# Identity matmuls before the first tiles, branches exchanged, attention and its filler reordered, last output in halves

### What is the reference?

```python
x = x + attn(layernorm(x))          # 4 x 2048 x 2048, causal, 16 heads of 128
x = x + ffn(layernorm(x))           # hidden 5632
# attn: Q, K = (x @ W.T + b) * 128 ** -0.25;  V = x @ Wv.T + bv
#       softmax(Q @ K.T, causal) @ V, then @ Wo.T + bo
# ffn:  qlinear(silu(qlinear(x, gate)) * qlinear(x, up), down)
#       qlinear: W = (wq - 128) * scale, wq int32 of 0 to 255
```

### What does the change do?

Five things: (1) before the transposes of the first, third and fourth tile TensorE runs 40, 40 and 20 matmuls of 128x128 on the identity, into a PSUM bank that nobody reads then; the first 40 wait for the first tile of x. (2) In all five programs the branch tests for an odd core first, so that the odd cores' code stands first and the even cores' in the `Else`. (3) The filler of the heads 13 to 15 on odd cores is shared out over the slots by weights. (4) On even cores `pe_av` of the middle group runs right after S(k) and no longer behind the other group's at the slot's end; on both roles ScalarE empties projections that end early in a slot before the exponentials, others of the first part after the first exponential; the wait for all `av_ev` moves from before the output projection to its first use of chunk 14. (5) The last output tile is computed, scaled, added and stored in two halves of 256 columns.

```diff
-    def avs(self, k):
+    def avs(self, k, late):
...
-            if r == 0 and 0 <= h < H:
+            if r == 0 and 0 <= h < H and self.av_late[g] == late:
                 out.append((h, g))
...
-            for pos in range(npos):
+            share = self.spread.get(h, [1] * npos)
+            cuts = [int(len(units) * sum(share[:pos]) / sum(share) + 1e-6) for pos in range(len(share) + 1)]
+            for pos in range(len(share)):
                 k = h * self.ns + pos // 2
-                out[k][pos % 2] += units[pos * len(units) // npos:(pos + 1) * len(units) // npos]
+                out[k][pos % 2] += units[cuts[pos]:cuts[pos + 1]]
...
+    def first_ends(self, k):
+
+        out, n = [], 0
+        for f, piece in self.fb[k][0]:
+            n += NCH // self.cut
+            if piece == self.cut - 1 and n <= 8 and f[0] != "o":
+                out.append(f)
+        return out
...
+         av_late=[True, False, True],      # Role(first=0)
+         av_late=[True, True],             # Role(first=9)
...
+         spread={13: [.5, 1., 1., 1.1, 2.2, 1.2, 2., 1.2, 1.9, 1.2, 1.8, 1.2, 1.4, .9],
+                 14: [.5, 1., 1., 1.1, 2.2, 1.2, 2., 1.2, 1.9, 1.2, 1.8, 1.2, 1.4, .9],
+                 15: [.5, 1., 1., 1.1, 2.2, 1.3, 2.2, 1.3, 2.1, 1.3, 2., 1.3, 1.8, 1.2, 1., 1.1, .8]}),
...
+        def dve_d_half(v, r, m, half):
+            n = 4 * r.no - 1
+            dm = n // r.no
+            c0 = 256 * half
+            ps = ring(jm(r, 2 * NSL - 1, "M2") + 1 + n + half)[:, c0:c0 + 256]
+            x = m.xs[n % len(m.xs)][:, c0:c0 + 256]
+            v.wait_ge(d_mm, n + half + 1)
+            v.wait_ge(sdl[dm % 2], 16 * (dm // 2 + 1))
+            v.tensor_tensor(ps, ps, m.sd[dm % 2][:, c0:c0 + 256], ALU.mult).then_inc(d_sc, 1)
+            v.wait_ge(d_sc, n + half + 1)
+            v.wait_ge(xsl[n % len(m.xs)], 16 * (n // len(m.xs) + 1))
+            v.tensor_tensor(x, x, ps, ALU.add).then_inc(d_ev, 1)
...
+                if i == 0:
+                    for f in between:
+                        act_proj(a, r, m, f)
...
             for k in range(r.nslot + 2):
+                for h, g in r.avs(k, False):
+                    act_av(a, r, m, h, g)
+                early = r.first_ends(k)
+                middle = [f for f in r.ends(k, 0) if f[0] != "o" and f not in early]
+                for f in early:
+                    act_proj(a, r, m, f)
                 if k < r.nslot:
-                    act_exp(a, r, m, k)
-                for f in r.ends(k, 0) + r.ends(k, 1):
-                    if f[0] != "o":
-                        act_proj(a, r, m, f)
-                for h, g in r.avs(k):
+                    act_exp(a, r, m, k, middle)
+                for f in ([] if k < r.nslot else middle) + [f for f in r.ends(k, 1) if f[0] != "o"]:
+                    act_proj(a, r, m, f)
+                for h, g in r.avs(k, True):
                     act_av(a, r, m, h, g)
...
+            def keep_busy(count):
+
+                for _ in range(count):
+                    t.matmul(bank(2)[:, 0:128], IDT.ap(), IDT.ap(), start=True, stop=True)
+
+            t.wait_ge(xl[0], 16)
+            keep_busy(40)
             pe_transpose_tile(t, m, 0)
...
+            keep_busy(40)
             pe_transpose_tile(t, m, 2)
...
+            keep_busy(20)
             pe_transpose_tile(t, m, 3)
...
                 if k < r.nslot:
                     pe_s(t, r, m, k)
+                for h, g in r.avs(k, False):
+                    pe_av(t, r, m, h, g)
                 for part in range(2):
...
-                for h, g in r.avs(k):
+                for h, g in r.avs(k, True):
                     pe_av(t, r, m, h, g)
-            t.wait_ge(av_ev, len(r.avn))
...
-            for n in range(early, 4 * r.no):
+            for n in range(early, 4 * r.no - 1):
                 for p in range(4):
                     pe_d_part(t, r, m, n, p)
+            for half in range(2):
+                pe_d_half(t, r, m, half)
...
-            with t.If(t.partition_id() % 2 == 0):
+            with t.If(t.partition_id() % 2 == 1):
+                pe_share(t, ROLES[1], last)
+            with t.Else():
                 pe_share(t, ROLES[0], first)
-            with t.Else():
-                pe_share(t, ROLES[1], last)
```

More of the change, by code:

```diff
@@ L39 @@
     av_slot: list
+    av_late: list
     vshare: list
@@ L44 @@
     cut: int
+    spread: dict
     def __post_init__(self):
@@ L75, in __post_init__ @@
         for k in range(self.nslot + 2):
-            for f in self.avs(k):
+            for f in self.avs(k, False) + self.avs(k, True):
                 self.avn[f] = len(self.avn)
@@ L160 @@
              [("v", 0, 7), ("q", 0, 0), ("q", 0, 1), ("k", 0, 2), ("q", 0, 2), ("v", 0, 8)]],
-         hw=384, dparts=[0, 8, 18, 31, 44], cut=2),
+         hw=384, dparts=[0, 8, 18, 31, 44], cut=2, spread={}),
     Role(first=9, no=7, nt=16, kw=512, qw=448,
          qt=[[6], [5], [4], [3], [2], [1], [0]], groups=[[3, 4, 5, 6], [0, 1, 2]], av_slot=[7, 8],
+         av_late=[True, True],
          vshare=[4, 3, 3, 3, 3, 4, 4, 4, 4, 4, 4, 4, 4, 0, 0],
@@ L168 @@
              [("v", 0, 14), ("k", 0, 3), ("q", 0, 1), ("v", 0, 15)]],
-         hw=448, dparts=[0, 12, 22, 33, 44], cut=4),
+         hw=448, dparts=[0, 12, 22, 33, 44], cut=4,
+         spread={13: [.5, 1., 1., 1.1, 2.2, 1.2, 2., 1.2, 1.9, 1.2, 1.8, 1.2, 1.4, .9],
+                 14: [.5, 1., 1., 1.1, 2.2, 1.2, 2., 1.2, 1.9, 1.2, 1.8, 1.2, 1.4, .9],
+                 15: [.5, 1., 1., 1.1, 2.2, 1.3, 2.2, 1.3, 2.1, 1.3, 2., 1.3, 1.8, 1.2, 1., 1.1, .8]}),
 ]
@@ L446, in sp_share @@
                 load_x1(s, r, m, n)
-            for n in range(nd):
+            for n in range(nd - 1):
                 dm, tt = n // r.no, n % r.no
@@ L456, in sp_share @@
                     load_sd(s, m, dm + 2)
+            i = (nd - 1) % nx
+            for half in range(2):
+                c0 = 256 * half
+                s.wait_ge(d_ev, nd + half)
+                s.dma_start(out=y_out.ap()[(r.no - 1) * 128:r.own, 1536 + c0:1536 + c0 + 256],
+                            in_=m.xs[i][:, c0:c0 + 256]).then_inc(yst[i], 16)
             for i in range(nx):
-                s.wait_ge(yst[i], 16 * len(range(i, nd, nx)))
+                s.wait_ge(yst[i], 16 * (len(range(i, nd, nx)) + (i == (nd - 1) % nx)))
         def load_sd(s, m, dm):
@@ L852, in dve_share @@
                 dve_shift_wd(v, r, m, 0, p)
-            for n in range(4 * r.no):
+            for n in range(4 * r.no - 1):
                 dve_d(v, r, m, n)
@@ L857, in dve_share @@
                     dve_shift_wd(v, r, m, dm + 1, (tt + 1) // 2 if tt == 5 else tt - 1)
+            for half in range(2):
+                dve_d_half(v, r, m, half)
         def act_std(a, i):
@@ L888, in act_proj, with act_exp @@
                 a.activation(m.vt[h % 2][:, part * 512:(part + 1) * 512], src, AF.Identity).then_inc(pj_ev, 1)
-        def act_exp(a, r, m, k):
+        def act_exp(a, r, m, k, between):
             a.wait_ge(s_mx, r.tb[k + 1])
@@ L1136, in pe_o @@
             for c in range(c1, NCH):
+                if n == 0 and c == OH:
+                    t.wait_ge(av_ev, len(r.avn))
                 c0 = c * r.own + tt * 128
@@ L1232, in pe_slab, with pe_d_half @@
             pe_product(t, r, s, "M2", w.s52[:, 1024:2048], b11)
+        def pe_d_half(t, r, m, half):
+            n = 4 * r.no - 1
+            dm, tt = n // r.no, n % r.no
+            j = jm(r, 2 * NSL - 1, "M2") + 1 + n + half
+            c0 = 256 * half
+            pe_bank_wait(t, r, j)
+            for p in range(4):
+                t.wait_ge(wd_cv, 4 * dm + p + 1)
+                k0, k1 = r.dparts[p], r.dparts[p + 1]
+                for k in range(k0, k1):
+                    w0 = (k - k0) * 512 + c0
+                    mm = t.matmul(ring(j)[:, c0:c0 + 256], m.a[k][:, tt * 128:(tt + 1) * 128],
+                                  m.wd[dm % 2][p][:, w0:w0 + 256], start=(k == 0), stop=(k == NHT - 1))
+            mm.then_inc(d_mm, 1)
         def pe_d_part(t, r, m, n, p):
@@ L1323, in sp_program @@
             load_x(s, first, 1)
-            with s.If(s.partition_id() % 2 == 0):
+            with s.If(s.partition_id() % 2 == 1):
+                sp_share(s, ROLES[1], last)
+            with s.Else():
                 sp_share(s, ROLES[0], first)
-            with s.Else():
-                sp_share(s, ROLES[1], last)
         def pool_program(g):
             load_wv(g, first, 0)
-            with g.If(g.partition_id() % 2 == 0):
+            with g.If(g.partition_id() % 2 == 1):
+                pool_share(g, ROLES[1], last)
+            with g.Else():
                 pool_share(g, ROLES[0], first)
-            with g.Else():
-                pool_share(g, ROLES[1], last)
         def dve_program(v):
-            with v.If(v.partition_id() % 2 == 0):
+            with v.If(v.partition_id() % 2 == 1):
+                dve_share(v, ROLES[1], last)
+            with v.Else():
```

(14 more changed lines are left out.)

### What does the profiler show before the change?

The page is one execution under the profiler, slowest core; times in us unless marked ns, Lnnn a source line. Parts: engine busy times, 40 slices in busy tenths (PEclk is TensorE's granted clock), DMA queues, the critical chain, the costliest instruction groups (busy, mean ns, idle before and its releaser), DMA issues.

```text
span 1698.9 us, 25938 instructions; the slowest of 8 cores (1695.6 to 1698.9 us)
## 1 busy us (share of the span) xinstructions
PE 1649.3 (97%) x9504; PEld 847.1 (50%) x9504; DVE 996.4 (59%) x1391; ACT 603.5 (36%) x703; POOL 114.2 (7%) x165
## 2 busy tenths in 40 slices
PE   3999999999999999999899999999999999999998
PEld 1555555555555555555444545555555554444444
DVE  4735555555555555556646688888888886142211
ACT  1534444433333433334410445555555552000000
POOL 0000000000000000000051011110000000000000
PEclk9999999999999999999999999999999999999999
DMA  9624111140111310031483665555555565996720
GB/s 232 219 55 83 26 26 21 18 75 14 26 26 30 71 26 14 13 75 26 114 209 69 217 101 100 100 100 100 99 100 99 101 102 95 192 220 136 179 50 32
DMA packets 39347, 152.37 MB, mean 90 GB/s; under 512 B 4912, under 2 KB 4912, under 8 KB 33712
## 3 DMA queue, kind: packets, MB, share of 16 engines
q0 software_dynamic: 22608, 103.29, 34.8%
q1 hardware_dynamic: 16608, 47.33, 8.4%
HBM read 239.21 MB, written 14.68 MB: 149 GB/s over the span
## 4 chain that ended last, share of the span: by engine, by line
PE 92%; DVE 3%; issue 3%; ACT 1%; DMA 1%; SPq 1%; DVEq 0%; ACTq 0%
PE PS L1038 30%; PE PS L1205 26%; PE PS L1247 16%; PE PS L1114 5%; PE PS L1138 4%; PE PS L1080 4%; PE PS L1097 4%; DVE SM L619 2%; PE PS L1170 1%; PE PS L992 1%; ACT AR L895 1%; DMA AR<-x 1%; SPq L1324 0%; PE PS L1082 0%; PE PS L1055 0%
## 5 line engine op out<-in xcount | busy, mean ns | idle before, releaser
L1038 PE MATMUL PS<-AR 128*128 128x512 bf16 (+1 forms) x2560 | 580.7, 375 | 6.5 <-ACT AR L874 5.0
L1205 PE MATMUL PS<-AR 128*128 128x448 bf16 x2352 | 445.2, 352 | 1.5 <-DVE AR L840 1.2
L1038 PEld LDWEIGHTS PS<-AR 128*128 128x128 bf16 x2560 | 241.3, 98 | 256.0 <-issue 16.1
L1205 PEld LDWEIGHTS PS<-AR 128*128 128x128 bf16 x2352 | 230.0, 98 | 216.7 <-issue 2.3
L895 ACT ACTIVATE AR<-PS,SM 128x2048 bf16<-128x2048 f32 (+6 forms) x112 | 184.5, 1647 | 314.6 <-DVE SM L619 314.6
L619 DVE TENSOR_REDUCE SM<-PS 128x1 f32<-128x2048 f32 (+6 forms) x112 | 211.7, 1891 | 99.7 <-PE PS L1082 95.4
L1247 PE MATMUL PS<-AR 128*128 128x512 bf16 x1232 | 266.1, 379 | 0.0
L647 DVE COPY AR<-PS 128x1024 bf16<-128x1024 bf16 x224 | 132.1, 590 | 152.6 <-PE PS L1097 152.1
L1247 PEld LDWEIGHTS PS<-AR 128*128 128x128 bf16 x1232 | 120.5, 98 | 145.3
L947 ACT ACTIVATE AR<-AR,SM 128x2048 bf16<-128x2048 bf16 x82 | 159.2, 1991 | 0.0
L1097 PEld LDWEIGHTS PS<-IDT,AR 128*128 128x128 bf16 x1456 | 99.1, 98 | 57.5 <-issue 11.1
(11 more groups left out here) (71 smaller groups left out, 1090.9 us busy)
## 6 DMA issues: line engine op xcount, KB each, us to landing
AR<-wgp POOLq DMA_DIRECT2D x44, 512.0 KB, 6.8
AR<-wup POOLq DMA_DIRECT2D x44, 512.0 KB, 6.7
AR<-x SPq DMA_DIRECT2D x16, 1024.0 KB, 7.0
AR<-wdp POOLq DMA_DIRECT2D x8, 1408.0 KB, 29.8
AR<-wvp POOLq DMA_DIRECT2D x16, 512.0 KB, 9.4
AR<-wkp POOLq DMA_DIRECT2D x16, 512.0 KB, 5.0
AR<-wqp POOLq DMA_DIRECT2D x16, 512.0 KB, 5.4
AR<-wop POOLq DMA_DIRECT2D x4, 2048.0 KB, 13.8
```

The costliest lines, as they stand in the source:

```text
L1038: mm = t.matmul(out, lhs, rhs, start=(c == 0), stop=(c == NCH - 1))
L1205: mm = t.matmul(ring(j)[:, 0:r.hw], w[:, c * 128:(c + 1) * 128], h[:, c, :], start=(c == 0), stop=(c == 7))
```

### What were the times without the change?

| what | us |
|---|---|
| median of 3 runs | 1700.75 (1700.59 to 1700.95) |
| the profiled execution, its own time | 1700.49 |
| its span on the slowest core (core 5) | 1698.9 |
| span of even cores 0, 2, 4, 6 | 1697.7, 1696.2, 1695.6, 1697.0 |
| span of odd cores 1, 3, 5, 7 | 1698.0, 1698.9, 1698.9, 1697.7 |
| core 5 busy: TensorE / VectorE / ScalarE | 1649.3 (97%) / 996.4 (59%) / 603.5 (36%) |
| core 0, 100 to 300 us: TensorE busy | 188.23 of 200 |
| core 1, 100 to 300 us: TensorE busy | 198.20 of 200 |
| core 1, 820 to 840 and 840 to 860 us: TensorE busy | 17.52 and 15.73 of 20 |

### What was expected?

The prediction took TensorE to bound both roles, with the odd cores still ending last: 1.5 + 1.5 + 6 + 0.8 = about 10 us less, so 1700.8 - 10 = 1691 us, range 1686 to 1696.

### What happened to the run time?

The edit hardly moved the run time (+0.32%).

The changed kernel takes 1706.2 us (median of 8 executions) against 1701.0 us before. The ratio is 1.0032, 95% interval 1.0022 to 1.0042, so it is slower by about 5.4 us.

A forecast was written before the change was run, and what follows sets the result against it.

The forecast's parts named there:

- The end: End of the kernel, odd cores: VectorE's 0.69 us steps and the last store halve, 0.8 us less.
- The last heads: Last heads, odd cores: weighted filler and the moved wait take away some 6 us of TensorE's waits.
- The start: Start, odd cores: about 1.5 us from the exchanged branches and 1.5 us from identity matmuls bringing the full clock earlier.
- The attention order: Attention, even cores: the second product's 13.2 us of waits for bank 5 go; these cores end about 14 us earlier.

### Why was the prediction wrong?

The prediction said 1691 us, 10 us less than before; the time was 1706.2 us, 5 us more. It summed four terms for the odd cores, which end last, and took it that they would still end last. They did. Two losses that the prediction did not have made the kernel slower, each shown by taking it out alone: the branches that were exchanged lengthen the end of the odd cores by about 4 us, and the filler that was moved opens waits behind which TensorE's clock falls, for about 5 us.

- **The end.** The prediction counted 0.8 us less because the last output is worked on in halves, and looked at VectorE's last steps only. It said that the odd cores' lag at the start would go with the code that stands second, and missed what the order of the branches does at the end. The time from the last addition to the end of the span was 2.6 us on odd and 5.4 to 5.7 us on even cores before; after the exchange it is 5.2 to 6.5 us on odd and 2.5 to 2.8 us on even ones. With nothing but the branches exchanged, the odd cores' tail went from 2.6 to 5.4 us and the kernel took 1705.0 and 1705.9 us. With the branches alone put back in the changed kernel it took 1701.7 us. This is one of the two main causes, worth about 4 us. The traces show instruction loads (3 to 4 packets) in that tail on the role that stands first, and none on the other. So the likely reading is that the role whose code stands first has to jump over the other's at its end and waits for the code behind it; the jump itself stands in no row. The Trainium skill, "Runtime: NRT & Kernel Launch", section "Instruction fetch mechanics", says that a taken branch to code outside the pages at hand has to fetch them by DMA first; the loads in the tail agree.
- **The last heads.** The prediction took 6 us off for the filler shared by weights, by reading TensorE's waits as a sum which filler would shorten. The sum stayed (13.2 us before and 13.5 us after on one core, against 11.8 to 12.2 us with even filler and the rest of the change), and the weights made three waits of 1.8 to 2.0 us where those for copies of transposes had been at most 1.0. Behind such a wait TensorE's granted clock fell to 0.50, and the next 16 matmuls took 4.98 us and not 3.29, in 11 of 12 places (three waits on each of four odd cores). With 24 unread matmuls put into those same waits, which left the useful work as late as it was, all 12 took 3.29 us and the kernel 1701.5 us; with the filler shared evenly it took 1701.9 us. This is the other main cause, worth about 5 us: some 4.6 us are the clock (11 times 1.69 us over four cores), the rest goes with the displaced filler. The prediction priced the clock where it expected a gain, at the start, and never asked what a longer wait would cost.
- **The start.** The prediction counted 1.5 us for the exchanged branches and 1.5 us for the clock which the identity matmuls would bring early. Both steps began as it said: the first statistics came at 7.5 us and not 12.6 on the mean of the odd cores (the 14.19 us that the prediction went by are the latest of the four), the 20 projection matmuls took 4.48 us on each of them and not 6.1 to 7.3, and the fourth tile's transposes began 1.9 us earlier. But the work ahead had been done sooner and TensorE then waited 3.5 us for that tile on one core, where before it hadn't waited: VectorE's program puts the fifth tile's statistics ahead of the fourth tile's normalization, and they waited 5.44 us for x. Its clock fell to 0.50, and 28 projection matmuls took 9.09 us and not 6.20. The fifth tile began 0.5 us later on the mean. A gain that is handed over as a wait can cost more than it saved. The cores differ by up to 3 us here, so the sign of the sum is not sure, only that 3 us did not come. The kernel before with only the branches exchanged has no identity matmuls and shows the same: 4.48 us for the 20 matmuls on three of four odd cores, a wait of 4.7 us and 7.71 us for the 28 on the same core, and the fifth tile 0.8 us later than before. So the wait goes with the exchange, and no gain of the identity matmuls is left by the fifth tile; the change without them was not measured.
- **The attention order.** Right in kind for the even cores and too small: the second product's wait for its bank fell from 13.2 to 0.8 us on core 0, but also the projections' wait for ScalarE, 15.9 us, to 0.4, which the prediction left out. The even cores ended 33 to 35 us earlier and not 14, 2.9 us of it by their shorter tail; that is worth nothing, as the odd ones set the time. The prediction gave the odd cores nothing but the moved wait; with both losses removed the stretch from their fifth tile to their last addition is 4.6 us shorter than before. About 3.0 us of that are there by the last product of 16 matmuls of probabilities and V (it starts 812.7 us behind the fifth tile and not 815.7), so they lie in the attention, where by the diff only ScalarE's order differs. Behind it, a wait of 1.1 us ahead of the output projection is gone (the moved wait), and VectorE's last multiplication and addition take 1.03 us together and not 1.56 (the halves). None of these was taken out alone.

On the mean of the odd cores the parts that paid gave 4.6 us; the start cost 0.5 us, the last heads 5.7 us and the end 3.5 us (4.0 by the branches, less 0.5 that the output in halves saves there). That makes 5.1 of the 5.2 us by which their spans grew. With the branches put back and the filler shared evenly the kernel takes 1696.8 us, 0.9970 of the kernel before (0.9959 to 0.9982).

### What carries over to other kernels?

A wait on TensorE is priced by its length and by the clock behind it: before filler is moved, look for the single waits that it opens, and not only for the sum that it closes. Where two roles share one program, the order of the branches costs at both ends; measure the time from the last useful instruction to the end of the span for each role; in this kernel the second place suits the role that ends last. A role with slack can be made much faster for nothing, so write the sum for the cores that set the time, and read their rows alone.

### What did the runs show of the hardware?

- Three waits of about 1.8 us, behind stretches of short matmuls, were enough to drop the granted clock to 0.50 in 11 of 12 places, and in 8 and 7 of 12 in two other kernels with the same filler. Single waits of up to 1.0 us in the last heads of the kernel before dropped it nowhere ahead of these products. The length of one wait doesn't settle it: in the kernel before, a wait of 1.66 us at about 131 us left the clock at 1.00 on all four odd cores, while on core 2 waits of 0.82 and 1.23 us with 3 matmuls of 384 columns between them, at 606 to 608 us, were followed by a fall to 0.50; the same two waits on core 0, at 609 to 611 us, were not. The same instructions on different cores did not fare alike: on core 5 the first of the three products took 3.29 us and the next two 4.98.
- 24 matmuls of 128 columns, 1.50 us of a gap of 2 us, kept the clock at 1.0 on all four odd cores.
- The code that stands second begins later, by 6 to 11 us (first instruction of VectorE at 3.7 to 5.8 us against 11.7 to 14.4 us in the changed kernel), yet the fifth tile is transposed at 51.9 us against 51.4 us before, since x arrives no sooner (VectorE of core 3 waits 5.44 us for the fifth tile's part). At the end, the code that stands first pays 2.6 to 2.8 us with the output stored whole, and about 4 us with it in halves. Why the halves make that tail longer (5.4 against 6.1 to 6.6 us) is open.
